# Preparing the next chunk's norms and projection inside a chunk's block loop, in the mixture stage of a language-model tower

### Which function is being tuned?

```python
x  = scan_layers(_layernorm(h))                    # 4096 tokens x 192
h  = h + x * rsqrt(mean(x*x) + EPS) * final_norm_w
xf = _layernorm(h)
z = einsum('nd,sdr->nsr', xf, P)                   # 8 subspaces of 16
scores = einsum('nsr,smr->nsm', z, C)              # 64 experts each
topv, topi = top_k(scores, 4)
w = softmax(topv)
hid = gelu(einsum('nsr,nskrh->nskh', z, W1[s, topi]) + b1[s, topi])
yl = einsum('nskh,nskhr->nskr', hid, W2[s, topi]) + b2[s, topi]
comb = einsum('nskr,nsk->nsr', yl, w).reshape(n, 128)
out = h + gelu(comb @ G1 + g1b) @ G2 + g2b
```

### What was edited?

The order of the mixture is changed. While chunk c runs its blocks, POOL, ACT, PE and DVE also work on chunk c+1: its x is turned, its mean square (now summed for all chunks in the opening) applied, the residual added, the layer norm done with POOL for the elementwise operations, and the projection, the first score and four of the eight z groups made. The output of chunk c is finished in the first tile of chunk c+1. The weights are split per tile of 128 tokens, three tiles' subtractions on POOL and the last tile's on DVE. The gate matmul of a block is issued after the hidden matmul of the next one, and its banks are two and no longer three. The opening splits w1 in 16 halves over two bank pairs. First and last chunk are written apart from the loop over chunks. The diff shows added lines, cut to the core:

```diff
+class Chunk:
+    def __init__(self, c, off=0):
+        self.c, self.off = c, off
+    def plus(self, n):
+        return Chunk(self.c, self.off + n)
+    def count(self, per, k):
+        return self.c * per + (self.off * per + k)
...
+        xt_p = c_bank[:, 0:2 * H].rearrange("p (b h) -> p b h", b=2)
+        sc_p = (c_bank, k_bank)
+        wt_p = b_bank[:, 1, 0, :]
+        gate_p = (b_bank[:, 1, 0, :], b_bank[:, 1, 1, :])
+        RING, GRING = len(h1_p), len(gate_p)
+        W1_PARTS = 2 * SP
+        HW1 = NW1 // 2
...
+        Z_AT = (66, 78, 90, 102, 2, 14, 26, 38)
+        PE_XT, PE_XFT, PE_ZT, PE_SCORE = (8, 13), (48, 53), 58, 126
+        ACT_XT, ACT_RSTD, ACT_XFT, ACT_ZT = (10, 15), 40, (50, 55), 60
+        DVE_MEAN, DVE_VAR = 30, 37
+        def chunks_loop(eng, chunk):
+            chunk(Chunk(0), first=True)
+            with eng.Fori(1, NCH - 1) as c:
+                chunk(Chunk(c))
+            chunk(Chunk(NCH - 1), last=True)
...
+            def load_h(n):
+                need(sp, hres_ready, n.count(1, 0))
+                sp.dma_start(h_in, h_scratch[:, n.part(CB), :]).then_inc(h_back, 16)
+            def store_out(c):
+                sp.wait_ge(o_ready, c.count(1, 1))
+                sp.dma_start(out[c.part(CB), :, :].rearrange("b s h -> s b h"), hres).then_inc(out_done, 16)
+            def chunk(c, first=False, last=False):
+                if not first:
+                    store_out(c.plus(-1))
+                    for n, ready in enumerate((whi_ready, wmid_ready, wlo_ready)):
+                        if q == 0:
+                            sp.wait_ge(ready, c.count(TILES, TILES))
+                        elif q >= 2 and n == 0:
+                            sp.wait_ge(gate_full, c.count(BLKS, PHASE * (q - 1)))
+                    if q == 1 and not last:
+                        load_h(c.plus(1))
...
+            def rest_of_w(c, t):
+                w = slice(t * 128, (t + 1) * 128)
+                pool.wait_ge(whi_ready, c.count(TILES, t + 1))
+                pool.tensor_tensor(wrest[:, :, w], wt32[:, :, w], w_parts[0][:, :, w], ALU.subtract
+                                   ).then_inc(wrest_ready, 1)
+                pool.wait_ge(wmid_ready, c.count(TILES, t + 1))
+                pool.tensor_tensor(w_parts[2][:, :, w], wrest[:, :, w], w_parts[1][:, :, w], ALU.subtract
+                                   ).then_inc(wlo_ready, 1)
+            def take_x(n):
+                need(pool, xt_full, n.count(2, 0))
+                x = x_all[:, :, n.part(CH)]
+                pool.tensor_tensor(xs, x, onesm[:, 0:1].unsqueeze(2).to_broadcast([KP, KT, CH]), ALU.mult
+                                   ).then_inc(xs_ready, 1)
+            def over_tiles(v):
+                return v.unsqueeze(2).to_broadcast([128, TILES, H])
+            def to_h(n):
+                pool.wait_ge(xr_kept, n.count(2, 2))
+                pool.tensor_tensor(h2, h2, over_tiles(x_rs[:, n.part(TILES)]), ALU.mult).then_inc(h2_scaled, 1)
+                pool.wait_ge(h2_scaled, n.count(1, 1))
+                pool.tensor_tensor(h2, h2, fw_v.unsqueeze(1).to_broadcast([128, TILES, H]), ALU.mult
+                                   ).then_inc(h2_weighed, 1)
+                pool.wait_ge(h2_weighed, n.count(1, 1))
+                pool.wait_ge(h_back, n.count(16, 16))
+                need(pool, xft_full, n.count(KT, 0))
+                pool.tensor_tensor(xf, h2, h_in, ALU.add).then_inc(hx_ready, 1)
+            def centre(n):
+                pool.wait_ge(mean_ready, n.count(1, 1))
+                pool.tensor_tensor(xf, xf, over_tiles(sm_mean), ALU.subtract).then_inc(hc_ready, 1)
+                pool.wait_ge(hc_ready, n.count(1, 1))
+                pool.tensor_tensor(sqm, xf, xf, ALU.mult).then_inc(hsq_ready, 1)
+            def norm_h(n):
+                pool.wait_ge(hrs_ready, n.count(1, 1))
+                pool.tensor_tensor(xf, xf, over_tiles(sm_rstd), ALU.mult).then_inc(xf_ready, 1)
+            def chunk(c, first=False, last=False):
+                for t in range(TILES - 1):
+                    rest_of_w(c, t)
+                if not first:
+                    pool.wait_ge(out_done, c.count(16, 0))
+                pool.wait_ge(hx_ready, c.count(1, 1))
+                pool.tensor_tensor(hres, h2, h_in, ALU.add).then_inc(hres_ready, 1)
+                if not last:
+                    n = c.plus(1)
+                    take_x(n)
+                    to_h(n)
+                    centre(n)
+                    norm_h(n)
...
+            take_x(Chunk(0))
+            for i in range(NCH):
+                need(pool, ss_full, i - 1)
+                x = x_all[:, :, i * CH:(i + 1) * CH]
+                pool.tensor_tensor(sqx[i % 2], x, x, ALU.mult).then_inc(sqx_ready, 1)
...
+            def keep_x(n, r):
+                act.wait_ge(xt_full, n.count(2, r + 1))
+                if r == 0:
+                    need(act, hres_ready, n.count(1, 0))
+                act.activation(h2[:, 2 * r:2 * r + 2, :], xt_p, ACT.Copy).then_inc(xr_kept, 1)
+            def inverse_std(n):
+                act.wait_ge(hvar_ready, n.count(1, 1))
+                act.activation(sm_vln, sm_var, ACT.Ln, bias=epst[:, 0:1], scale=1.0 / H).then_inc(hln_ready, 1)
+                act.wait_ge(hln_ready, n.count(1, 1))
+                act.activation(sm_rstd, sm_vln, ACT.Exp, scale=-0.5).then_inc(hrs_ready, 1)
+            def keep_xf(n, k):
+                act.wait_ge(xft_full, n.count(KT, k + 1))
+                act.activation(xf_t[:, k, :], c_bank[0:KP, :], ACT.Copy).then_inc(xft_ready, 1)
+            def keep_z(n):
+                act.wait_ge(zt_full, n.count(1, 1))
+                need(act, zs_full, n.count(SP, 0))
+                act.activation(z_t, c_bank[:, :], ACT.Copy).then_inc(zt_ready, 1)
...
+            def take_weight(c, t):
+                w = slice(t * 128, (t + 1) * 128)
+                act.wait_ge(wt_full, c.count(TILES, t + 1))
+                act.activation(wt32[:, :, w], wt_p.rearrange("p (s t) -> p s t", s=4), ACT.Copy).then_inc(wt_kept, 1)
+                act.wait_ge(wt_kept, c.count(TILES, t + 1))
+                act.activation(w_parts[0][:, :, w], wt32[:, :, w], ACT.Copy).then_inc(whi_ready, 1)
+            def weight_middle(c, t):
+                w = slice(t * 128, (t + 1) * 128)
+                act.wait_ge(wrest_ready, c.count(TILES, t + 1))
+                act.activation(w_parts[1][:, :, w], wrest[:, :, w], ACT.Copy).then_inc(wmid_ready, 1)
+            def finish(c):
+                act.wait_ge(hg_used, c.count(BLKS // 4, BLKS // 4))
+                act.activation(comb, y_bank[:, :], ACT.Copy).then_inc(comb_ready, 1)
+                act.wait_ge(g1_full, c.count(1, 1))
+                act.activation(g1o[0:GH, :], f_bank[0:GH, :], ACT.Gelu_apprx_tanh, bias=g1b_v).then_inc(g1_ready, 1)
+            def chunk(c, first=False, last=False):
+                n = c.plus(1)
+                    if first:
+                        z_high(c, t)
+                        z_middle(c, t)
+                    act.wait_ge(dif_ready, c.count(TILES, t + 1))
+                    if t >= 1:
+                        weight_middle(c, t - 1)
+                    take_weight(c, t)
+                weight_middle(c, TILES - 1)
+                    act.wait_ge(h1_full, c.count(BLKS, b + 1))
+                        act.wait_ge(hg_used, c.count(BLKS // 4, (b - HID) // 4 + 1))
+                    for lag, part in ((2, z_high), (6, z_middle)):
+                        k = z_at(b, lag)
+                        if k is not None and (k >= 4 or not last):
+                            part(c if k >= 4 else n, k)
+                    if not last:
+                        if b in ACT_XT:
+                            keep_x(n, ACT_XT.index(b))
+                        if b == ACT_RSTD:
+                            inverse_std(n)
+                        if b in ACT_XFT:
+                            keep_xf(n, ACT_XFT.index(b))
+                        if b == ACT_ZT:
+                            keep_z(n)
+                finish(c)
...
+            for u in range(W1_PARTS + 1):
+                if u < W1_PARTS:
+                    w1_high(u)
+                if u >= 1:
+                    w1_middle(u - 1)
+                if u in (2, 3):
+                    keep_x(p, u - 2)
+                if u == 9:
+                    act.wait_ge(ss_full, NCH)
+                    act.activation(x_ln, k_bank[:, 0:NB], ACT.Ln, bias=epst[:, 0:1], scale=1.0 / H
+                                   ).then_inc(xln_ready, 1)
+                    act.wait_ge(xln_ready, 1)
+                    act.activation(x_rs, x_ln, ACT.Exp, scale=-0.5).then_inc(xrs_ready, 1)
+                if u == 14:
+                    inverse_std(p)
...
+            def w1_less_high(u):
+                dve.wait_ge(w1_hi_ready, u + 1)
+                need(dve, w1_built, u - 1)
```

(283 more changed lines are left out.)

181 lines of the change are left out of this document (21 added, 160 removed).

### What does the profiler show before the change?

The page is one execution under the profiler, slowest core; times in us unless marked ns, Lnnn a source line. Parts: engine busy times, 40 slices in busy tenths (PEclk is TensorE's granted clock), DMA queues, the critical chain, the costliest instruction groups (busy, mean ns, idle before and its releaser), DMA issues.

```text
span 12810.4 us, 204354 instructions
## 1 busy us (share of the span) xinstructions
PE 11177.2 (87%) x64152; PEld 6811.9 (53%) x64240; DVE 10340.8 (81%) x8535; ACT 9758.6 (76%) x20515; POOL 9562.7 (75%) x4813
## 2 busy tenths in 40 slices
PE   4999999999999999999999999999999999766657
PEld 2555555555555555555555555555555555422212
DVE  6888888888888888888888888888888888666666
ACT  5887888788878887888888887888788878555545
POOL 5888888888888888888888888888888888500000
PEclk7999999999999999999999999999999999878878
DMA  2111111111111111111111111111111111100000
GB/s 61 54 53 46 57 55 53 45 57 55 53 45 54 58 51 49 52 57 51 50 52 57 55 48 50 57 55 48 50 54 58 48 50 54 40 12 12 13 13 11
DMA packets 591676, 605.75 MB, mean 47 GB/s; under 512 B 47729, under 2 KB 580898, under 8 KB 590242
## 3 DMA queue, kind: packets, MB, share of 16 engines
q1 hardware_dynamic: 587554, 585.62, 14.2%
q0 software_dynamic: 3072, 6.30, 0.2%
HBM read 568.73 MB, written 10.49 MB: 45 GB/s over the span
## 4 chain that ended last, share of the span: by engine, by line
POOL 38%; issue 22%; PE 22%; DVE 13%; ACT 3%; POOLq 1%; DVEq 0%; DMA 0%; SPq 0%; ACTq 0%; another core or an unknown queue 0%
POOL state L538 30%; DVE state L965 5%; PE b_bank L1275 5%; PE y_bank L1288 4%; POOL exp_t L563 3%; POOL xn_rs L529 2%; POOL dt_w L552 2%; PE y_bank L1407 2%; DVE u_buf L928 1%; PE c_bank L1320 1%; POOL gated L545 1%; PE k_bank L1228 1%; PE f_bank L1220 1%; DVE u_buf L936 1%; ACT d_b L872 1%
## 5 line engine op out<-in xcount | busy, mean ns | idle before, releaser
L538 POOL TENSOR_TENSOR state<-state,c_bc 128x1024 f32<-128x1024 f32 x3072 | 7639.7, 2490 | 1410.3 <-DVE state L965 1393.9
L965 DVE TENSOR_TENSOR_SCAN state<-decay,b_bank 128x1024 f32<-128x1024 f32 x3072 | 6990.4, 2279 | 1709.4 <-PE b_bank L1275 1658.4
L706 ACT ACTIVATE decay<-dt_w,ea 128x508 f32<-128x508 f32 x6144 | 4025.3, 708 | 230.2 <-DVE state L965 194.7
L1275 PE MATMUL b_bank<-d_b,dtu_t 64*128 64x256 f32 x24576 | 3562.8, 409 | 385.7 <-DVE state L965 159.5
L1288 PEld LDWEIGHTS y_bank<-ident,state 128*128 128x128 f32 x24576 | 2840.4, 143 | 1254.7 <-issue 1123.5
L1288 PE MATMUL y_bank<-ident,state 128*128 128x128 f32 x24576 | 3317.3, 279 | 8.9 <-POOL state L538 7.9
L1275 PEld LDWEIGHTS b_bank<-d_b,dtu_t 64*128 64x128 f32 x24576 | 2165.2, 190 | 1089.0 <-issue 668.3
L719 ACT ACTIVATE d_b<-id,bt 128x64 f32<-128x64 f32 x8192 | 2054.8, 335 | 0.0
L1220 PE MATMUL f_bank<-xn_rs,win 96*128 96x512 f32 x1536 | 894.8, 711 | 142.8 <-POOL xn_rs L529 138.6
L1320 PE MATMUL c_bank<-gated,wbk 128*96 128x512 f32 x1536 | 722.5, 606 | 3.1 <-POOL gated L545 2.2
L647 ACT ACTIVATE exp_t<-u_buf 128x512 f32<-128x512 f32 x384 | 239.3, 623 | 637.2 <-DVE u_buf L928 637.2
(11 more groups left out here) (224 smaller groups left out, 11286.1 us busy)
## 6 DMA issues: line engine op xcount, KB each, us to landing
c_bc<-c_scratch SPq DMA_DIRECT2D x1024, 512.0 KB, 3.6
win<-in_w_in_dram SPq DMA_DIRECT2D x16, 576.8 KB, 4.3
c_scratch<-bct SPq DMA_DIRECT2D x512, 8.0 KB, 1.5
wbk<-in_w_back_dram SPq DMA_DIRECT2D x16, 288.0 KB, 4.2
xn_rs<-dt_w SPq DMA_DIRECT2D x32, 128.0 KB, 2.2
xn_rs<-state SPq DMA_DIRECT2D x32, 128.0 KB, 2.3
xn_rs<-win SPq DMA_DIRECT2D x32, 128.0 KB, 2.3
h_scratch<-c_bc SPq DMA_DIRECT2D x4, 768.0 KB, 3.4
```

The costliest lines, as they stand in the source:

```text
L538: pool.tensor_tensor(s_j, s_j, c_bc[:, QN * q:QN * q + QN, 2 * S * pr:2 * S * (pr + 1)].rearrange("p n (b t) -> p b n t", b=2), ALU.mult). ...
L706: act.activation(decay[:, grp % 3, :, n, 1:S], nd[:, :, 1:S], ACT.Exp, scale=ea[:, a:a + 1]).then_inc(decay_full, 1)
L965: dve.tensor_tensor_scan(state[:, j % RS, :, :, :].rearrange("p a n t -> p (a n t)"), decay[:, j // 2 % 3, 2 * pr:2 * pr + 2, :, :].rearra ...
L1275: ins = pe.matmul(out_v, dtu_t[rows, i, 2 * pr + h, :], d_b[rows, pr, h, QN * q:QN * q + QN, :], start=True, stop=True)
```

### How long did it take before?

| | before |
|---|---|
| median of 3 runs | 12812.32 us (12810.07 to 12816.03) |
| profiled execution | 12812.37 us, span 12810.4 us |
| busy PE / DVE / ACT / POOL | 87% / 81% / 76% / 75% of the span |
| window 11320 to 11400 (blocks of chunk 0 for the most part): PE / DVE / ACT / POOL | 69.18 / 56.81 / 56.60 / 0.00 us of 80 |
| window 11400 to 11500 (next chunk up to its blocks): PE / DVE / ACT / POOL | 41.41 / 55.56 / 37.02 / 0.00 us of 100 |

### Faster or slower?

The kernel now needs 2.3% less time.

The changed kernel took 12517.59 us (median of 4 runs, 12514.99 to 12529.01) against 12811.19 us before (4 runs, 12805.0 to 12816.03): a ratio of 0.9773, with a 95% interval of 0.9756 to 0.979, so 294 us less.

What follows compares the result with a forecast made beforehand. The prediction took the mixture's chunk chain as latency-bound, no engine full. Net 40 us for each of seven chunks (280), first chunk even, last some 10, opening 50: in all 340 us, giving 12,470 us, range 12,385 to 12,560.

Steps and rivals of the forecast that it cites:

- Main cause: Mixture, chain of a chunk: for seven chunks the norms and projection and the tail leave it, 35.5 us.
- Growth of the block loop: Block loop: four more z groups, turns, copies and three ScalarE table loads add 12 us, to about 125.
- The tiles: Four top-k tiles of a chunk: 26 to 29 us plus one or two of waiting, about 10 saved from 38.4.
- The first chunk: First chunk of the mixture: about even, no net gain or loss.
- The split per tile: Between top-k tiles and blocks: only a quarter of the last conversions stays before the transfer, about 6 us saved.
- The opening: Start of the mixture, w1 split in halves with two banks: conversions overlap matmuls, 50 us saved of 114.
- The last chunk: Last chunk of the mixture: gains some 10 us by not preparing a successor.
- The other side: Block loop, two gate banks: every block waits for the multiply, 0.35 us each, 358 us, 12,830 us; chance of slower 0.02.

### Why the prediction came out in its range, and where its terms were off

The forecast was 12,470 us, faster by 340; measured were 12517.59, faster by 294, inside the range of 12,385 to 12,560. ACT is ScalarE, DVE VectorE and POOL GpSimd; the block loop runs from a chunk's first gate matmul to the end of its last multiply, and MAX8 is the first operation of its top-k.

- **Main cause, as forecast.** The gain comes from taking the next chunk's norms and projection off the chain of a chunk and running them under its 128 blocks. With this work alone put back behind the blocks the kernel took 12723.42 us, and the stretch behind the scan layers took 1611.8 us for 1427.7: 184 of the 286 us that the change saves there (1713.6 to 1427.7). Before, PE, ACT and DVE worked in turns on this work, POOL not at all, and 37.6 us lay between the last multiply of a chunk and the next chunk's first MAX8; after, 2.4 us or none.
- **Growth of the block loop: the term that was sized too small.** The prediction put it at 12 us, since the engines have gaps. It was 17, from 111.0 to 128.3 us. The last chunk, which prepares no successor, took 113.6 us, and chunk 1 took 113.8 with the preparation put behind its blocks: 2 of the 17 come with the new order and the two gate banks, and 15 with the preparation. The prediction named the three table loads of ScalarE, but took their cost to be taken up by gaps like the rest. With the logarithm and exponential replaced by copies the loop took 121.9 us: 6.4 us of the growth are these loads. They hold ACT for over 4 us, TensorE runs dry for 3.42, and its granted clock is 0.76 in the mean over the next 14 us. The other 8 us go with TensorE's own share of the work, as far as the traces show: without the loads it is busy for 113.0 us of the loop, with the preparation behind the blocks for 105.4, and idle for 9 and 8. Already before, it was busy for 102.4 of 111 us; the gaps were in the other engines. No run put back TensorE's share by itself.
- **A term that was missing.** At the five boundaries inside the hardware loop over chunks, DVE is idle for 2.3 to 2.4 us before the first MAX8, marked "issue"; at the first and the last boundary, where one of the two chunks is written outside that loop, there is no such gap. That is 12 us, but not all of it is lost: behind a gap the first tile takes 7.9 us, without one 9.0 (chunks 2 and 1). What of the loop's edge it is stays open.
- **The tiles.** The prediction saved about 10 us on four tiles; in chunk 1 it was 7.5 (38.4 to 30.9), for the first tile takes 9.0 us with the last chunk's output sum in it, and the last tile's final product is held up by POOL for 1.6. The first chunk was to be even; from its first MAX8 to its last multiply it took some 14 us more. Its four tiles alone took 43.9 us, 5.5 more than before: it still makes its z groups there, and ACT and POOL now split weights in between.
- **The split per tile.** The prediction saved 6 us; 7.1 are read off before the first gate matmul. With the weights split at once again the kernel took 12567.93 us and the stretch behind the scan layers 33 us more, some 4 us per chunk. The mechanism was right, the size a little below the forecast.
- **The opening.** The prediction saved 50 us; it was 42.3, from 132.0 to 89.7. Fifteen half rounds, most about 3.5 us apart, follow the first, in place of seven about 10.2 apart, with the first norms between them. This part was read from the traces, not put back by itself.
- **The last chunk** was to gain some 10 us and gained 12.7.
- **The other side didn't happen.** Two gate banks for three were to cost 0.35 us per block, 45 us per chunk, if every block waited for the multiply. No run shows the 0.35. The loop without preparation is 2.3 us longer (113.6 for 111.3 in the same chunk before), 0.02 per block. That the gate matmul, issued one block late, hides the round trip fits this, but no run put its place back.

For each of seven chunks the prediction had 40 us, and measured were 33 in the mean: 49 us of the shortfall. The opening fell 8 short; the last chunk, and scan layers that ended 6.2 us earlier though untouched, give a little back.

### What carries over to other kernels?

Where engines work in turns on a serial stretch ahead of a long pipelined loop, the stretch of the next pass can move under the loop of this one; here that was worth 184 us, though 15 of every 41 us moved came back as a longer loop. Two things are worth sizing beforehand. One is the moved work of the engine that the loop already keeps busy, TensorE with 102.4 of 111 us, as little of it fell into gaps. The other is any operation that holds one engine while the others wait for it: three table loads in a row were 6.4 of those 15. Small effects are best read from the stage that changed, as an untouched stage moved by up to 24.5 us between the profiled executions.

### What did the runs show of the hardware?

POOL can hold up DVE. In the changed kernel's timeline, chunk 1: DVE's final product of the third and of the fourth tile, and POOL's sum that starts just ahead of the fourth.

```profile
11379.83 0.69 DVE L1332 TENSOR_TENSOR gated<-rel_t,small 128x512 f32<-128x512 f32 x1
...
11386.57 1.79 POOL L697 TENSOR_TENSOR dtu_t<-z_buf 128x768 f32<-128x768 f32 x1
11386.58 2.33 DVE L1332 TENSOR_TENSOR gated<-rel_t,small 128x512 f32<-128x512 f32 x1
```

The same operation takes 2.33 us for 0.69, and ends 0.55 us after POOL's end (11388.36). It does so in chunks 1 to 7, and it lies on the chain to the first gate matmul: 1.6 us of each, some 11 us in all. In the kernel with the weights split at once POOL's sum starts earlier, and in chunk 2 the product takes 1.22 us and again ends 0.55 us after the sum (11577.66 for 11577.11). The multiplies in the block loop, which read one operand from PSUM, keep their time while POOL works (a row marked x2 or x3 holds two or three of them):

```profile
11411.92 1.47 POOL L672 TENSOR_TENSOR z_buf<-z_buf,bt 128x768 f32<-128x768 f32 x1 [21.26 <-ACT z_buf L946]
11412.48 1.28 DVE L1347 TENSOR_TENSOR d_b<-d_b,b_bank 128x512 f32<-128x512 f32 x2 [0.85 <-PE b_bank L1665]
11413.47 1.82 POOL L674 TENSOR_TENSOR z_buf<-z_buf,wbk 128x768 f32<-128x768 f32 x1
11414.05 0.69 DVE L1347 TENSOR_TENSOR d_b<-d_b,b_bank 128x512 f32<-128x512 f32 x1 [0.29 <-ACT d_b L1018]
```

The Trainium skill, SBUF — State Buffer, section SBUF: two separate sides, says that a DVE operation with two SBUF inputs and a POOL operation that reads SBUF share one port pair, and that whichever starts first keeps it for the whole instruction. The trace agrees, with 2.33 us for 0.69.
